# Projecting keys, values and queries chunk by chunk between the attention steps of a fused transformer layer stack

### What does this kernel compute?

```python
q = x @ Wq.T
k, v = jnp.split(x @ Wkv.T, 2, axis=-1)          # x: 2048 x 1024 per core, 16 heads of 64
q = q * dh ** (-0.5)
sim = einsum('bhid,bhjd->bhij', q, k)            # causal mask
e = exp(sim - max(sim))
out = einsum('bhij,bhjd->bhid', e, v) / (sum(e) + 1e-8)
x = layernorm(x + out @ Wo.T)
# then for l in range(2): x = x + local_attention(shift(x)); x = x + mlp(layernorm(shift(x)))
# and x = layernorm(x_before_the_two_layers + x)
```

### What does the change do?

The start stage projects keys, values and queries of chunk 0 only, 24 groups, each weight arriving in eight pieces that TensorE takes one after the other. The keys, values and queries of chunk c + 1 become fill groups between the attention steps of chunk c, so that chunks 0, 1 and 2 carry 24 such groups each instead of 8. Wk, Wq and Wv stay in SBUF until the last of them is used: Wk and Wq lie in the regions of the fp32 rows of x of chunks 2 and 3, two chunks of bf16 x in the region of chunk 1, and Wo has a buffer of its own. The fp32 rows of x are therefore loaded later, and the chunks of bf16 x one at a time. The query buffer holds 16 blocks instead of 10. The fill copies of keys and values are VectorE's, as those of queries were. In chunks 1 and 2 the Wo groups come in the last two pairs of heads, in chunk 3 in pairs 1 to 4 as before. Layer-norm sums and casts use other buffers, and chunk 0's sums move to pair 1 of chunk 2, chunk 1's to pair 1 of chunk 3. The last piece of the next layer's qkv weight is issued earlier.

```diff
 def pe_start(pe, e):
     for dc in range(DC):
         pe.wait_ge(*g.on("wk%d" % dc))
         pe.wait_ge(*g.on("xb0%d" % dc))
         for f in range(8):
-            i = pe.matmul(out=bank(e, f), lhsT=wA(e, 0, dc, f * 128, 128), rhs=xb(e, 0, dc),
+            i = pe.matmul(out=bank(e, f), lhsT=wk(e, dc, f * 128, 128), rhs=xb(e, 0, dc),
                           start=(dc == 0), stop=(dc == DC - 1))
...
-    for n, (tc, f) in enumerate(KORDER):
...
-    for k, (tt, fc) in enumerate(VORDER):
...
+    for dc in range(DC):
+        pe.wait_ge(*g.on("wv%d" % dc))
+        for k in range(8):
+            if dc == 0:
+                pe.wait_ge(*g.on("pg_out%d" % (k % 2), k))
+            i = pe.matmul(out=bank(e, k), lhsT=xb(e, 0, dc, (k // 2) * 128, 128),
+                          rhs=wv(e, dc, (k % 2) * 512, 512), start=(dc == 0), stop=(dc == DC - 1))
...
+    for dc in range(DC):
+        pe.wait_ge(*g.on("wq%d" % dc))
+        for f in range(8):
...
+            i = pe.matmul(out=bank(e, f), lhsT=wq(e, dc, f * 128, 128), rhs=xb(e, 0, dc),
...
+def run_of(what, f0, f1):
+    return [(what, f) for f in range(f0, f1)]
+
+
+KVQ = run_of("k", 0, 8) + run_of("v", 0, 8) + run_of("q", 0, 8)
+QKV = run_of("q", 0, 8) + run_of("k", 0, 8) + run_of("v", 0, 8)
 GROUPS = [
-    [("Q", h) for h in range(8)],
-    [("Q", 0)] + [("Q", h, h - 1) for h in range(1, 7)] + [("Q", 7, 6, 7)],
-    [("SQ", 0)] + [("Q", h, h - 1) for h in range(1, 7)] + [("Q", 7, 6, 7)],
-    [("S",), ("W", 0, 1), ("W", 2, 3), ("W", 4, 5), ("W", 6, 7), ("",), ("S",), ("",)],
+    [KVQ[3 * h: 3 * h + 3] for h in range(8)],
+    [(KVQ + run_of("w", 0, 8))[4 * h: 4 * h + 4] for h in range(8)],
+    [QKV[0:4], [("s", 0)] + QKV[4:7], QKV[7:11], QKV[11:15], QKV[15:20], QKV[20:24],
+     run_of("w", 4, 8), run_of("w", 0, 4)],
+    [[], [("s", 1), ("w", 0)], run_of("w", 1, 3), run_of("w", 3, 5), run_of("w", 5, 8), [], [("s", 2)], []],
 ]
+W_LAST = (7, 7, 3, 7)
+LAST_QKV = (("q", 7), ("q", 7), ("v", 7))
...
 def pe_fill_a(pe, e, tc, hp):
     for what, f in groups(tc, hp):
...
-        if what == "q":
+        if what in ("q", "k", "v"):
+            if (what, f) == groups(tc, 0)[0]:
+                pe.wait_ge(*g.on("xload%d" % (tc + 1)))
             for dc in range(DC):
-                i = pe.matmul(out=bank(e, at), lhsT=wA(e, 0, dc, f * 128, 128), rhs=xb(e, tc + 1, dc),
-                              start=(dc == 0), stop=(dc == DC - 1))
+                if what == "v":
+                    i = pe.matmul(out=bank(e, at), lhsT=xb(e, tc + 1, dc, (f // 2) * 128, 128),
+                                  rhs=wv(e, dc, (f % 2) * 512, 512), start=(dc == 0), stop=(dc == DC - 1))
+                else:
+                    w = wq(e, dc, f * 128, 128) if what == "q" else wk(e, dc, f * 128, 128)
+                    i = pe.matmul(out=bank(e, at), lhsT=w, rhs=xb(e, tc + 1, dc), start=(dc == 0),
+                                  stop=(dc == DC - 1))
...
 def pe_scores(pe, e, tc, n, hp, j):
     if j == 0:
...
-        else:
-            pe.wait_ge(*g.on("q_out", tc, hp))
+        elif hp == 0:
+            pe.wait_ge(*g.on("qkv_out", tc, *LAST_QKV[tc - 1]))
...
 def dve_fill_a(dve, e, tc, hp):
...
+            if what == "q":
+                i = dve.tensor_scalar(out=qA(e, tc + 1, f), in0=bank(e, at), scalar1=0.125, scalar2=None,
+                                      op0=ALU.mult)
+            elif what == "k":
+                i = dve.tensor_copy(out=kT(e, f, (tc + 1) * 512, 512), in_=bank(e, at))
+            else:
+                i = dve.tensor_copy(out=vA8(e, 4 * tc + 4 + f // 2, f % 2), in_=bank(e, at))
+            i.then_inc(*g.done("qkv_out", tc + 1, what, f))
...
 def pool_attn_a(pool, e, tc):
     g = e.g
+    if tc < 2:
+        pool.wait_ge(*(g.on("pg_mm", 23) if tc == 0 else g.on("qkv_mm", 1, "q", 7)))
+        pool_xload(pool, e, tc + 2)
     for hp in range(8):
...
         if (tc, hp) == (3, 1):
-            pool_wqkv(pool, e, 0, 0, 7)
+            pool_wqkv(pool, e, 0, 0, DC)
...
 def pool_start(pool, e):
     for dc in range(DC):
-        pool.dma_start(out=wA(e, 0, dc, 0, 1024), in_=e.wkv_d[dc * 128:(dc + 1) * 128, 0:1024]).then_inc(
+        pool.dma_start(out=wk(e, dc, 0, 1024), in_=e.wkv_d[dc * 128:(dc + 1) * 128, 0:1024]).then_inc(
             *g.landed("wk%d" % dc))
         pool.dma_start(out=xb(e, 0, dc), in_=e.xt_d[dc * 128:(dc + 1) * 128, 0:512]).then_inc(
             *g.landed("xb0%d" % dc))
-    for tc in range(1, NCH):
-        pool.dma_start(out=xb8(e, tc), in_=e.xt_d[:, tc * 512:(tc + 1) * 512].rearrange(
-            "(d p) t -> p d t", p=128)).then_inc(*g.landed("xload%d" % tc))
-    weights("wv", 1, e.wkv_d[:, 1024:2048])
-    pool.wait_ge(*g.on("pg_mm", 31))
-    weights("wq", 0, e.wq_d)
-    pool.wait_ge(*g.on("pg_mm", 63))
-    weights("wo", 1, e.wo_d)
+    for dc in range(DC):
+        pool.dma_start(out=wv(e, dc, 0, 1024), in_=e.wkv_d[dc * 128:(dc + 1) * 128, 1024:2048]).then_inc(
+            *g.landed("wv%d" % dc))
+    for dc in range(DC):
+        pool.dma_start(out=wq(e, dc, 0, 1024), in_=e.wq_d[dc * 128:(dc + 1) * 128, :]).then_inc(
+            *g.landed("wq%d" % dc))
+    pool_xload(pool, e, 1)
+    for dc in range(0, DC, 2):
+        pool.dma_start(out=bf(e, A_W + 16384 + dc * 2048, 2048).rearrange("p (d c) -> p d c", d=2),
+                       in_=e.wo_d[dc * 128:(dc + 2) * 128, :].rearrange("(d p) c -> p d c", p=128)
+                       ).then_inc(*g.landed("wo", *(() if dc == DC - 2 else (dc,))))
...
 def sp_phase_a(sp, e):
-    sp.wait_ge(*g.on("pg_mm", 63))
+    sp.wait_ge(*g.on("pg_mm", 23))
     sp_x(sp, e, 0)
-    sp_x(sp, e, 1)
     sp_oT(sp, e, 0)
+    sp.wait_ge(*g.on("qkv_mm", 2, "q", 7))
+    sp_x(sp, e, 1, 4, 8)
     sp_oT(sp, e, 1)
+    sp.wait_ge(*g.on("qkv_mm", 3, "v", 7))
+    sp.wait_ge(*g.on("x_in1", 4))
+    sp_x(sp, e, 1, 0, 4)
+    sp_x(sp, e, 2)
     sp_spill(sp, e, 0)
...
```

More of the change, by code:

```diff
@@ L151 @@
 A_KT, A_V, A_W, A_Q, A_ON, A_OT, A_P, A_M1, A_RS, A_RD = (
-    0, 32768, 66048, 107008, 117248, 125440, 133632, 139776, 141824, 143872)
+    0, 32768, 66048, 98816, 117248, 125440, 133632, 139776, 141824, 143872)
 def kT(e, f, c0, n, p0=0, p1=128):
@@ L164, in vA8, with xregion, wq, wk @@
     return bf(e, A_V + (tt * 1040 + fc * 520) * 2, 520).rearrange("p (h c) -> p h c", h=8)[:, :, 0:64]
+def xregion(e, tc, o, n):
+    o = tc * DC * XW + o // 4
+    return e.xt[:, o: o + n // 2].bitcast(BF16)
 def xb(e, tc, dc, c0=0, n=512):
-    o = (3 - tc // 2) * DC * XW + (tc % 2) * 2048 + dc * 256
-    return e.xt[:, o: o + 256].bitcast(BF16)[:, c0: c0 + n]
+    return xregion(e, 1, (1 - tc % 2) * 8192 + dc * 1024, 512)[:, c0: c0 + n]
 def xb8(e, tc):
-    o = (3 - tc // 2) * DC * XW + (tc % 2) * 2048
-    return e.xt[:, o: o + 2048].bitcast(BF16).rearrange("p (d c) -> p d c", d=8)
+    return xregion(e, 1, (1 - tc % 2) * 8192, 4096).rearrange("p (d c) -> p d c", d=8)
 def qA(e, tc, f, c0=0, n=512, p0=0, p1=128):
-    return bf(e, A_Q + ((tc * 8 + f) % 10) * 1024 + c0 * 2, n, p0, p1)
-def wA(e, half, dc, c0, n):
-    return bf(e, A_W + half * 16384 + dc * 2048 + c0 * 2, n)
+    return bf(e, A_Q + ((tc * 8 + f) % 16) * 1024 + c0 * 2, n, p0, p1)
+def wq(e, dc, c0, n):
+    return xregion(e, 3, dc * 2048, 1024)[:, c0: c0 + n]
+def wk(e, dc, c0, n):
+    return xregion(e, 2, dc * 2048, 1024)[:, c0: c0 + n]
+def wv(e, dc, c0, n):
+    return bf(e, A_W + dc * 2048 + c0 * 2, n)
+def wo(e, dc, c0, n):
+    return bf(e, A_W + 16384 + dc * 2048 + c0 * 2, n)
 def pA(e, n, side, c0=0, k=512):
@@ L323, in spread @@
     return ap.unsqueeze(1).to_broadcast([128, k, 512])
-KORDER = [(tc, f) for tc in range(NCH) for f in range(8)]
-VORDER = [(tc * 4 + tl, fc) for tc in range(NCH) for tl in range(4) for fc in range(2)]
 def steps(tc):
@@ L352, in pe_start @@
                 i.then_inc(*g.done("pg_mm", f))
-    for n, (tc, f) in enumerate(KORDER):
[L354 to L360, removed]
-                          start=(dc == 0), stop=(dc == DC - 1))
-        i.then_inc(*g.done("pg_mm", n))
-    for k, (tt, fc) in enumerate(VORDER):
[L364 to L378, removed]
-                          start=(dc == 0), stop=(dc == DC - 1))
-        i.then_inc(*g.done("pg_mm", n))
+    for dc in range(DC):
[5 more added lines that the diff above has]
+                          rhs=wv(e, dc, (k % 2) * 512, 512), start=(dc == 0), stop=(dc == DC - 1))
+            if dc == DC - 1:
+                i.then_inc(*g.done("pg_mm", 8 + k))
@@ L383, in act_start @@
+    for dc in range(DC):
+        pe.wait_ge(*g.on("wq%d" % dc))
+        for f in range(8):
+            if dc == 0:
+                pe.wait_ge(*g.on("pg_out%d" % (f % 2), 8 + f))
+            i = pe.matmul(out=bank(e, f), lhsT=wq(e, dc, f * 128, 128), rhs=xb(e, 0, dc),
+                          start=(dc == 0), stop=(dc == DC - 1))
+            if dc == DC - 1:
+                i.then_inc(*g.done("pg_mm", 16 + f))
 def act_start(act, e):
     g = e.g
-    for n in range(0, 32, 2):
```

(163 more changed lines are left out.)

### Where does the old version spend its time?

The page is one execution under the profiler, slowest core; times in us unless marked ns, Lnnn a source line. Parts: engine busy times, 40 slices in busy tenths (PEclk is TensorE's granted clock), DMA queues, the critical chain, the costliest instruction groups (busy, mean ns, idle before and its releaser), DMA issues.

```text
span 2145.7 us, 32031 instructions; the slowest of 8 cores (2130.1 to 2145.7 us)
## 1 busy us (share of the span) xinstructions
PE 1830.3 (85%) x11184; PEld 820.1 (38%) x11360; DVE 837.6 (39%) x1132; ACT 850.7 (40%) x1373; POOL 559.5 (26%) x669
## 2 busy tenths in 40 slices
PE   5998888886876776999999999967766999999895
PEld 1443333343332343444344444423333444444342
DVE  0213222112674686222432221856761224423436
ACT  0126777886333676123222100446761223223302
POOL 2004443343263165122001100641651221011001
PEclk8999988897897587999999999985988999999998
DMA  9433011332333577495014431245877874244312
GB/s 135 67 71 69 2 21 41 74 79 67 87 102 82 119 136 136 76 151 99 11 21 78 74 59 37 62 93 122 139 149 108 128 119 79 40 69 79 64 40 79
DMA packets 259274, 175.07 MB, mean 82 GB/s; under 512 B 191452, under 2 KB 203996, under 8 KB 259120
## 3 DMA queue, kind: packets, MB, share of 16 engines
q0 software_dynamic: 47248, 85.65, 25.3%
q1 hardware_dynamic: 211872, 87.38, 17.8%
HBM read 179.95 MB, written 16.78 MB: 92 GB/s over the span
## 4 chain that ended last, share of the span: by engine, by line
PE 67%; ACT 8%; DVE 7%; issue 6%; SPq 5%; DMA 5%; POOL 2%; DVEq 0%; ACTq 0%; POOLq 0%
PE PS L1400 28%; PE PS L1438 15%; ACT AR L556 4%; SPq L1041 4%; PE PS L520 3%; DMA AR<-AR 3%; PE PS L501 3%; PE PS L369 3%; ACT AR L1273 2%; PE PS L360 2%; PE PS L1163 2%; DVE AR L1208 2%; PE PS L844 2%; DMA XT<-xt 2%; PE PS L1116 1%
## 5 line engine op out<-in xcount | busy, mean ns | idle before, releaser
L1400 PE MATMUL PS<-AR 128*128 128x512 bf16 (+1 forms) x2700 | 601.4, 380 | 3.6 <-issue 1.2
L1400 PEld LDWEIGHTS PS<-AR 128*128 128x128 bf16 (+1 forms) x2752 | 268.8, 99 | 324.5 <-issue 11.9
L1438 PE MATMUL PS<-AR 128*128 128x512 bf16 (+1 forms) x1377 | 317.0, 381 | 15.6 <-DVE AR L1564 13.4
L1564 DVE SCALAR_TENSOR_TENSOR AR<-PS,FBIA,AR 128x512 bf16<-128x512 f32 (+1 forms) x176 | 131.9, 750 | 460.5 <-ACT AR L1487 460.4
L556 ACT ACTIVATE AR<-PS 128x1024 bf16<-128x1024 f32 (+1 forms) x320 | 276.8, 899 | 84.0 <-PE PS L501 76.9
L1487 ACT ACTIVATE AR<-PS,FBIA 128x512 bf16<-128x512 f32 (+1 forms) x176 | 120.7, 687 | 444.6 <-PE PS L1400 444.4
L1373 POOL DMA_DIRECT2D AR<-fw1p x172 | 91.7, 539 | 570.1 <-PE PS L1400 492.6
L1273 ACT ACTIVATE AR<-PS,AR 128x640 bf16<-128x640 f32 (+4 forms) x256 | 183.7, 723 | 127.9 <-DVE AR L1208 73.2
L1438 PEld LDWEIGHTS PS<-AR 128*128 128x128 bf16 (+1 forms) x1408 | 132.5, 98 | 201.2 <-issue 58.5
L1208 DVE TENSOR_REDUCE AR<-PS 128x2 f32<-128x1280 f32 (+4 forms) x128 | 169.1, 1322 | 85.5 <-PE PS L1116 84.9
L520 PE MATMUL PS<-AR 128*128 128x65 bf16 x2176 | 127.7, 200 | 33.3 <-DVE AR L583 20.3
(11 more groups left out here) (108 smaller groups left out, 1945.2 us busy)
## 6 DMA issues: line engine op xcount, KB each, us to landing
AR<-fw1p POOLq DMA_DIRECT2D x172, 256.0 KB, 4.6
AR<-fw POOLq DMA_DIRECT2D x42, 256.0 KB, 7.5
XT<-xt SPq DMA_DIRECT2D x4, 2048.0 KB, 13.8
xin_spill<-XT SPq DMA_DIRECT2D x4, 2048.0 KB, 8.6
AR<-rot SPq DMA_DIRECT2D x32, 256.0 KB, 4.4
AR<-AR SPq DMA_DIRECT2D x256, 32.0 KB, 1.8
XT<-xin_spill POOLq DMA_DIRECT2D x4, 2048.0 KB, 14.9
out_xt<-XT SPq DMA_DIRECT2D x32, 256.0 KB, 2.3
```

The lines of the kernel that those rows point to most:

```text
L1400: i = pe.matmul(out=bank(e, b0 + gate, 0, 512, 0, m), lhsT=w1(e, i0, gate, dc * 128, m), rhs=h2n(e, hh, dc, ch * 512), start=(dc == 0), st ...
L1438: i = pe.matmul(out=bank(e, b0 + k), lhsT=w2(e, c, (dc + k) * 128, 128, HCS[c]), rhs=u(e, c, ch * 512, 512, HCS[c]), start=(c == 0), stop= ...
L1564: dve.scalar_tensor_tensor(out=u(e, c, ch * 512, 512, hcs), in0=bank(e, b0, 0, 512, 0, hcs), scalar=e.B1A(l, c)[0:hcs], in1=gg(e, k, hcs), ...
```

### What were the times without the change?

| what | us |
|---|---|
| time before, median of 3 runs | 2146.76 (2145.66 to 2148.16) |
| the profiled execution's own time | 2147.39 |
| span of its slowest core, the one profiled | 2145.7 |
| TensorE (PE) busy in that span | 1830.3 (85%) |
| ScalarE (ACT) busy | 850.7 (40%) |
| VectorE (DVE) busy | 837.6 (39%) |
| GpSimd (POOL) busy | 559.5 (26%) |

### What was expected?

The prediction took loads to pace the shortened start and TensorE to bound chunks 0 to 2: 92 us off the start less 61 us added to the attention gave 31 off, leaned to 34, so 2112 us, range 2090 to 2134.

### What happened to the run time?

Change in run time: -1.4%.

The changed kernel takes 2116.99 us (median) against 2146.76 us before, 29.8 us less: the ratio is 0.9862, with an interval of 0.9843 to 0.9882. The span of the changed kernel's slowest core is 2115.1 us, against 2145.7.

What follows compares the result with a forecast made beforehand.

Steps and rivals of the forecast that it cites:

- the forecast's own sum, 31 us: Whole kernel: 92 us off the start less 61 us added to the attention, 31 us off.
- The last 3 us of the forecast: Whole kernel: likelihood leans to a little more than 31 us off, so 34.
- The start loses 92 us: Start stage: with 48 of 72 groups taken out, the attention really starts at 61 us instead of 153.
- the last piece of Wq: Start stage: the remaining 24 groups are paced by 7 MB of loads, this piece landing near 52 to 55 us.
- The wait for x of chunk 1: Before the first fill group: one more MB must land, and TensorE meets that group in order.
- The moved groups cost 84 us less what they cover: Attention, chunks 0 to 2: 48 groups add 84 us, less covered idle time and a clock gain; it grows by 61 us.
- Idle time covered: Chunks 0 to 2: denser fills cover some 18 of TensorE's 31 us idle, much of it behind normalisations and exponentials.
- waits at the chunk boundaries: Chunk boundaries: the next chunk's first scores wait for the last fill copy, costing some 3 us.
- The clock of chunk 2 rises, 8 us: Chunk 2: with twice the fill groups the granted clock goes from 0.88 to near full, worth about 8 us.
- All behind the attention keeps its work and its time: Chunk 3 and all behind it: they keep their work, with no change in time counted.
- The other side of the forecast: Attention: at clock 0.85 the 84 us become 99, old groups slow, nothing is covered; about 2165 us; slower given 0.07.

Runs made afterwards that it cites:

- run 28: Not a run label: in "128 matmuls of values and queries run 28 us", "run" is a verb and 28 us a duration in the start stage.

### Why was the prediction right, and where its terms were off?

The forecast was 2112 us, 34 less than before, and 2116.99 was measured, 29.8 less. **The cause of the gain:** the start stage lost 90.6 us, while the 48 projection groups cost the attention's chunks 0 to 2 only 66.6 us, not the 84 us that they cost at full clock in a stretch of their own, because between the steps they fill waits of TensorE (its idle time there fell from 30.9 to 20.9 us) and hold its clock up (0.88 to 0.96 in chunk 2, worth some 7.6 us). Run in one burst per chunk, the same groups made the kernel take 2174.46 us, 57 us more and 1.3% slower than before the change: spreading them is what makes this a gain.

That the forecast's own sum, 31 us, meets the 30.6 us between the two profiled spans is partly luck. The attention grew by 68.0 us where 61 were forecast, and the part behind it, put at nothing, gave 8.0 back on the core profiled. The last 3 us of the forecast, from 31 to 34, had no row behind them.

- **The start loses 92 us.** Measured: 90.6. The total was right by two errors that offset each other. The forecast had the attention begin at 153 us before and 61 us after; it was 156.7 and 66.1. It also took the new start to be paced by loads up to the last piece of Wq. The trace shows otherwise: the loads pace it to 37 us only, then 128 matmuls of values and queries run 28 us nearly back to back, and nothing waits for Wq. The 5 us between 61 and 66 are this step's miss. The wait for x of chunk 1, foreseen, took 2.5 us, at the head of chunk 0.
- **The moved groups cost 84 us less what they cover.** The mechanism held, a term was off. Idle time covered was put at 18 us, less 3 for waits at the chunk boundaries, and measured at 10.0 in all: 4.0, 4.5 and 1.5 us in chunks 0, 1 and 2. The boundaries cost 0.9 us, at the first alone. The forecast had the idle time lie behind normalisations and exponentials, from waits read over all four chunks; but 14.9 of the 19.8 us behind exponentials were in chunk 3, and chunks 0 to 2 had 4.9, which became 2.1. Their 6.1 us behind GpSimd's mask, not named in the forecast, became 0.2. In chunks 0 and 1 the wait for the normalisation of the pair before fell from 13.0 to 4.3 us; in chunk 2 it rose from 2.3 to 8.3 us, 6.4 of them in three waits behind a layer-norm multiplication of 3.13 us on VectorE, which now stands right ahead of the normalisation and beside a GpSimd subtraction. This is read from the trace; no run moved the multiplication.
- **The clock of chunk 2 rises, 8 us.** Busy time there grew by 20.4 us instead of the 28.0 of sixteen groups at 1.75 us, so 7.6 us (an estimate from these two numbers). This was the boldest step, and two runs bear it out: with the groups in bursts, bare attention steps in chunk 1 ran at 0.50 for 40 us and the bursts at 1.00; with 24 groups added to chunk 3 its clock went from 0.83 to 0.98, and 42 us of matmuls cost 12.1 us. The levels are 1.2 and 2.4 GHz. The Trainium skill's page "TensorE: Matmul & The Clock Gate", Part 1, says of the gate that "the default state is throttled, and activity releases the throttle". These two runs agree in that the stretches with projection groups had the higher clock. What sets the level of one stretch stays open: the first 10 us of the changed kernel's chunk 3 are bare steps too and ran at 1.00.
- **All behind the attention keeps its work and its time.** This step failed, in the kernel's favour. One weight load's issue, 0.58 us on GpSimd, moved from just behind the last score to an earlier place. With it gone, VectorE's first cast for the next projection lasted 1.5 us beside GpSimd's subtractions instead of 8.4, and TensorE waited 6.1 us for the two instead of 11.4. With that issue alone put back, the 8.4 us and the longer wait (11.0 to 11.4 us on every core) were back, the kernel took 2124.08 us, 7 us more, and the mean span of its cores was 5.7 us longer. On the mean of the cores the part behind the attention became 4.1 us shorter; what makes up the rest of the 8.0 us on the core profiled, the record does not show.

The other side of the forecast, 2165 us, supposed a lower clock and nothing covered. It did not come about with the groups spread, but the kernel with the bursts came out 9 us above it, with the clock at 0.81, 0.78 and 0.87 in chunks 0 to 2.

### What carries over to other kernels?

Work moved into an engine's stretch of short, dependent steps is not priced by its own time: count the engine's idle time there, and the granted clock, which denser work can raise. Spread it between the steps; here the same groups in a block cost 57 us more. Then see what the added work pushes in front of the step that the next engine waits for: here it was a multiplication behind which TensorE waited 6.4 us in all. And look at how two engines fall together at a seam: here 0.6 us of issue on one decided whether the other's cast took 1.5 or 8.4 us.

### What did the runs show of the hardware?

A granted clock of 0.50 was not confined to an idle TensorE: bare attention steps kept it 85.5% busy (8.55 of 10 us) and ran at 0.50 all the while, for 40 us on end from 160 to 200 us in the kernel with bursts. Nor did bare steps always bring it: at the head of chunk 3 of the changed kernel they ran at 1.00 with TensorE busy 8.15 of 10 us.

Beside four GpSimd subtractions of 2.16 us each, a VectorE cast of 128x2048 from float32 to bf16 took either 1.5 us, in turn with them, or 8.4 us, behind all of them. A layer-norm multiplication of 128x1024 took 3.13 us when it began 0.13 us after a subtraction of 2.18 us, and 1.22 us with none beside it. The Trainium skill's page "SBUF — State Buffer", section "Who interferes with whom", says that the two engines share a port pair, and that when a VectorE instruction in a two-port mode meets one of GpSimd, whoever issues first has the pair for the whole instruction while the other fully blocks. The casts' turns after the change agree: GpSimd's second subtraction lasted 3.15 us there, and the four together 11.53 us instead of 8.56. Why the cast in the kernel before sat through all four, and not just the one that was running, no run here explains.
